# Staging the query weights in the key/value stage, and norms of output tiles as five steps laid between evictions

### What is the reference?

```python
x = x + layernorm(attn(layernorm(x)))      # 8 x 4096 x 1024, float32
x = x + layernorm(ffn(layernorm(x)))

def attn(x):                               # linear attention, 16 heads of 64
    q = elu(x @ Wq + bq) + 1; k = elu(x @ Wk + bk) + 1; v = x @ Wv + bv
    kv = einsum('bhsd,bhse->bhde', k, v)   # over all tokens
    a = einsum('bhsd,bhde->bhse', q, kv)
    return (sigmoid(x @ Wg + bg) * a) @ Wo + bo

def ffn(x):                                # hidden width 4096
    h = bit_linear(x, w1)                  # rows quantised to 8 bits, weights ternary
    h = silu(depthwise_conv1d(h, conv_w, conv_b))    # three taps along the tokens
    return bit_linear(h, w2)
```

### What was edited?

- First stage: Wk and Wv are loaded in eight pieces to eight slots in place of four pieces to two; the small bias and tap loads are issued behind them. Wq is loaded and split into halves during the tiles 26 to 30, in the memory of the ternary output; the first chunk's inputs are loaded there too. TensorE leaves the barrier after the stage and waits for the four evictions of the last tile alone.
- Second stage: the norm of a tile is cut into five steps. The two late tiles of a chunk go through each step together, between the first four query evictions; the evictions of output halves stand singly between the steps of the two early tiles. The transposes of the late tiles stand behind the seventh query product and the second gate product (they stood behind the fourth and the seventh), the first one's eviction behind all eight query evictions.
- End of the second stage: the last output product is ahead of the transposes of the two late tiles; the first two column chunks of the third stage are loaded ahead of the barrier; the last two tiles go through the steps together.
- Third stage: the column maximum takes six pair maxima together at the sixth and ends with three numbers for each column; the output product waits for the two halves of the accumulator one at a time.

```diff
-            for n in range(4):
-                wd, c = (wk_d, wv_d)[n // 2], n % 2
-                if n >= 2:
-                    e.wait_ge(s_wl, 4 * (n - 1))
+            for n in range(8):
+                wd, c = (wk_d, wv_d)[n // 4], n % 4
+                if n >= 4:
+                    e.wait_ge(s_wl, 2 * (n - 3))
...
+                if TERN0 + 17 <= i < TERN0 + 21:
+                    for n in (2 * (i - TERN0 - 17), 2 * (i - TERN0 - 17) + 1):
...
+                        e.dma_start(out=wst1[n % 2], in_=wq_d[n * 128:(n + 1) * 128, :]).then_inc(s_wpl[n % 2], 16)
+                if i == TERN0 + 18:
+                    e.wait_ge(s_q2, 16)
+                    xt_load(0)
...
                     e.wait_ge(s_gmm, 64)
+                    for b in range(2):
+                        e.wait_ge(s_xqs[b], 48)
+                    for b in range(4):
+                        e.wait_ge(s_ivs[b], 32)
+                    chunk_load(0)
+                    chunk_load(1)
                     for n in range(4):
                         e.dma_start(out=w2q[:, 8 * n:8 * (n + 1), :],
...
-            barrier(t, s_b1)
+            for s_read in (s_xth, s_xtl, s_kb, s_vb):
+                t.wait_ge(s_read, NT)
...
-                            if j >= 2 and k == 0 and fo in (3, 6):
-                                quantised_transpose(4 * (j - 2) + (2 if fo == 3 else 3))
+                            if j >= 2 and 8 * k + fo == 6:
+                                quantised_transpose(4 * (j - 2) + 2)
+                            if j >= 2 and 8 * k + fo == 9:
+                                quantised_transpose(4 * (j - 2) + 3)
                 if j >= 1:
-                    if j == NC2:
-                        quantised_transpose(4 * (j - 2) + 2)
-                        quantised_transpose(4 * (j - 2) + 3)
...
+                        if j == NC2 and tl in (1, 2):
+                            quantised_transpose(4 * (j - 2) + 1 + tl)
...
                 if s == 0:
-                    if m >= 1:
-                        t.wait_ge(s_fev, 2 * m)
                     for tl in range(2):
+                        if m >= 1:
+                            t.wait_ge(s_fev, 2 * m - 1 + tl)
...
             for j in range(NC2 + 1):
                 late = 4 * (j - 2) + 2
-                if j >= 2:
-                    tile_chain(late)
+                i0 = 4 * (j - 1)
                 if j < NC2:
                     for fo in range(8):
                         n = 8 * j + fo
                         pp = pr5[(24 * j + fo) % 5]
+                        if j >= 2 and fo < 4:
+                            for stage in ((tile_1,), (tile_2, tile_3), (tile_4,), (tile_5,))[fo]:
+                                stage(late)
+                                stage(late + 1)
...
-                        if j >= 2 and fo == 1:
-                            tile_chain(late + 1)
...
                 if j >= 1:
-                    i0 = 4 * (j - 1)
-                    o_evict(i0)
-                    o_evict(i0 + 1)
-                    tile_chain(i0)
-                    o_evict(i0 + 2)
-                    tile_chain(i0 + 1)
-                    o_evict(i0 + 3)
+                    o_evict(i0, 0)
+                    o_evict(i0, 1)
+                    tile_1(i0)
+                    tile_2(i0)
+                    o_evict(i0 + 1, 0)
+                    o_evict(i0 + 1, 1)
+                    tile_3(i0)
+                    tile_4(i0)
+                    tile_5(i0)
+                    o_evict(i0 + 2, 0)
+                    tile_1(i0 + 1)
+                    tile_2(i0 + 1)
+                    o_evict(i0 + 2, 1)
+                    tile_3(i0 + 1)
+                    tile_4(i0 + 1)
+                    tile_5(i0 + 1)
+                    o_evict(i0 + 3, 0)
+                    o_evict(i0 + 3, 1)
...
+                    if n == 5:
+                        own.wait()
+                        own.done(v.tensor_reduce(out=mf[:, :, 2], in_=mx[:, :, :, :].rearrange("p a t b -> p t a b"),
+                                                 axis=AX.XY, op=OP.max))
+                    if n == 7:
                         own.wait()
                         if r >= 16:
                             v.wait_ge(s_ct, r // 16)
-                        v.tensor_reduce(out=cmx[:, :], in_=mx[:, :, :, :].rearrange("p a t b -> p t a b"),
-                                        axis=AX.XY, op=OP.max).then_inc(s_cm, 1)
+                        v.tensor_reduce(out=cmx[:, :], in_=mf[:, :, :], axis=AX.X, op=OP.max).then_inc(s_cm, 1)
```

More of the change, by code:

```diff
@@ L21 @@
 NC2 = 8
-MEAN0, TERN0 = 0, 10
+TERN0 = 9
 EPS = 1e-5
@@ L116, in build_nc @@
         es0.close()
+        qstage = sb1("qstage", [128, 8, D])
+        qneg = sb1("qneg", [128, DH], BF16)
+        qpos = sb1("qpos", [128, DH], BF16)
+        wqout = sb1("wqout", [128, 2, DH], FP8)
+        wst1 = [wqout[:, n, :].bitcast(F32) for n in range(2)]
         bkB = sb1("bkB", [128, D])
@@ L159, in build_nc @@
         wq_l = sb2("wq_l", [128, 8, D], FP16)
+        xh_b = sb2("xh_b", [128, 4, D], FP16)
+        xl_b = sb2("xl_b", [128, 4, D], FP16)
+        qe = sb2("qe", [128, 2, 512])
+        qf = sb2("qf", [128, 2, 512])
         wg_h = sb2("wg_h", [128, 8, D], FP16)
@@ L227, in build_nc @@
             sem(n) for n in ("s_v", "s_b1", "s_b2", "s_bld", "s_iota", "s_const", "s_zp"))
-        s_wld = [sem("s_wld0"), sem("s_wld1")]
+        s_wld = [sem(f"s_wld{n}") for n in range(8)]
         s_wh, s_wl = sem("s_wh"), sem("s_wl")
@@ L299, in offset, with barrier, xt_load @@
             v.tensor_tensor(out=st[:, 6:7], in0=st[:, 2:3], in1=st[:, 5:6], op=OP.mult).then_inc(s_fac, 1)
-        def barrier(eng, s_bar):
+        def barrier(eng, s_bar, engines):
             eng.drain().then_inc(s_bar, 1)
-            eng.wait_ge(s_bar, 5)
+            eng.wait_ge(s_bar, engines)
         def sync_program(e):
+            def xt_load(j):
+                if j >= 1:
+                    e.wait_ge(s_gmm, 8 * j)
+                else:
+                    e.wait_ge(s_xst[0], 64)
+                    e.wait_ge(s_xst[1], 64)
+                e.dma_start(out=xh_b[:, :, :], in_=xnth_d[4 * j:4 * j + 4].transpose([1, 0, 2])).then_inc(s_xt, 16)
+                e.dma_start(out=xl_b[:, :, :], in_=xntl_d[4 * j:4 * j + 4].transpose([1, 0, 2])).then_inc(s_xt, 16)
             def x_load(i):
@@ L339, in sync_program @@
                     e.dma_start(out=bvB[:], in_=bv_d[None, :].broadcast_to([128, D])).then_inc(s_bld, 16)
[L340 to L348, removed]
+            e.dma_start(out=bqcol[:], in_=bq_d.rearrange("(c p) -> p c", p=128),
+                        allow_slow_non_contiguous=True).then_inc(s_bld, 16)
+            e.dma_start(out=bgcol[:], in_=bg_d.rearrange("(c p) -> p c", p=128),
+                        allow_slow_non_contiguous=True).then_inc(s_bld, 16)
+            for k in range(3):
+                e.dma_start(out=wcol[k][:], in_=cw_d[:, k].rearrange("(s p) -> p s", p=128),
+                            allow_slow_non_contiguous=True).then_inc(s_bld, 16)
+            e.dma_start(out=cbcol[:], in_=cb_d.rearrange("(s p) -> p s", p=128),
+                        allow_slow_non_contiguous=True).then_inc(s_bld, 16)
             x_load(2)
@@ L359, in sync_program @@
                     nq += 1
+                if TERN0 + 17 <= i < TERN0 + 21:
+                    for n in (2 * (i - TERN0 - 17), 2 * (i - TERN0 - 17) + 1):
+                        if n < 2:
+                            e.wait_ge(s_qst[n], 128)
+                        else:
+                            e.wait_ge(s_w2s, n - 1)
+                        e.dma_start(out=wst1[n % 2], in_=wq_d[n * 128:(n + 1) * 128, :]).then_inc(s_wpl[n % 2], 16)
+                if i == TERN0 + 18:
+                    e.wait_ge(s_q2, 16)
+                    xt_load(0)
             for b in range(2):
                 e.wait_ge(s_qld[b], 256)
-                e.wait_ge(s_wld[b], 32)
+                e.wait_ge(s_wpl[b], 64)
+            for n in range(8):
+                e.wait_ge(s_wld[n], 16)
             for b in range(3):
@@ L394, in quantised_store @@
                             in_=amx[:, i % 4, 3:4], allow_slow_non_contiguous=True).then_inc(s_ivs[i % 4], 16)
[L396 to L399, removed]
+            for n in range(8, 12):
                 w_load(n)
@@ L403, in sync_program @@
             xr_load(1)
-            for n in range(8, 24):
+            for n in range(12, 24):
                 w_load(n)
@@ L434, in sync_program @@
                 e.wait_ge(s_ivs[b], 128)
[L435 to L442, removed]
+                e.wait_ge(s_w2ld[b], 64)
+            barrier(e, s_b2, 5)
             def residual_load(m):
@@ L503, in gpsimd_program @@
                 g.wait_ge(s_qst[b], 128)
[L504 to L509, removed]
+            barrier(g, s_b1, 4)
+            for i in range(0, NT, 4):
+                for tl in range(2):
```

(115 more changed lines are left out.)

123 lines of the change are left out of this document (61 added, 62 removed).

### What did one profiled run look like?

The page is one execution under the profiler, slowest core; times in us unless marked ns, Lnnn a source line. Parts: engine busy times, 40 slices in busy tenths (PEclk is TensorE's granted clock), DMA queues, the critical chain, the costliest instruction groups (busy, mean ns, idle before and its releaser), DMA issues.

```text
span 3323.6 us, 47794 instructions; the slowest of 8 cores (3301.4 to 3323.6 us)
## 1 busy us (share of the span) xinstructions
PE 2825.8 (85%) x15788; PEld 1487.8 (45%) x15788; DVE 1872.0 (56%) x3273; ACT 1460.5 (44%) x2089; POOL 562.6 (17%) x618
## 2 busy tenths in 40 slices
PE   3999999997799898989898884527999999999997
PEld 1455555553344343434343432214655555555553
DVE  3445888853432524334342525238888788878872
ACT  3663333331421423233332323124666776767665
POOL 0111222210000000000000000001233343434335
PEclk9999999998899999999998996759999999999999
DMA  8772444411401222223241304960021111112101
GB/s 208 242 232 84 149 165 159 146 39 59 150 26 45 42 50 40 58 32 64 27 72 42 52 13 54 135 71 9 9 68 34 35 42 60 35 35 64 38 27 51
DMA packets 139460, 246.01 MB, mean 74 GB/s; under 512 B 62032, under 2 KB 88656, under 8 KB 137168
## 3 DMA queue, kind: packets, MB, share of 16 engines
q1 hardware_dynamic: 131664, 217.77, 27.2%
q0 software_dynamic: 7552, 25.18, 1.9%
HBM read 175.79 MB, written 67.13 MB: 73 GB/s over the span
## 4 chain that ended last, share of the span: by engine, by line
PE 63%; DVE 14%; ACT 7%; issue 7%; DMA 5%; SPq 3%; POOL 1%; DVEq 1%; ACTq 0%; POOLq 0%
PE pr L644 13%; PE ph L695 10%; PE pk L563 10%; PE pv L563 10%; PE po L666 6%; PE po2a L714 5%; PE po2b L714 5%; DMA xqt<-xqs 2%; DVE mx L1304 1%; DVE ph L1260 1%; PE pkv L612 1%; DVE cmx L1311 1%; ACT ot L850 1%; DVE xr L1160 1%; ACT ot L857 1%
## 5 line engine op out<-in xcount | busy, mean ns | idle before, releaser
L695 PE MATMUL ph<-xqT,w1q_s 128*128 128x258 bf16 x4096 | 552.8, 278 | 61.6 <-DVE Y L1269 39.7
L695 PEld LDWEIGHTS ph<-xqT,w1q_s 128*128 128x128 fp8e4 x4096 | 396.4, 99 | 251.4 <-issue 120.9
L926 ACT ACTIVATE ph<-hb,cbcol,w1col 128x256 f32<-128x256 f32 x512 | 290.1, 567 | 364.7 <-DVE hb L1255 364.2
L294 POOL TENSOR_TENSOR st<-st,cst 128x1 f32<-128x1 f32 x96 | 80.6, 839 | 1749.3 <-DVE st L288 1736.6
L714 PE MATMUL po2a<-w2q_s,hq 128*128 128x512 fp8e4 x1024 | 309.0, 384 | 0.8 <-ACT hq L959 0.8
L714 PE MATMUL po2b<-w2q_s,hq 128*128 128x512 fp8e4 x1024 | 309.5, 384 | 0.0
L529 POOL TENSOR_TENSOR Y<-Y,sc2B 128x512 f32<-128x512 f32 x256 | 287.9, 1157 | 77.4 <-ACT sc2B L979 77.2
L1269 DVE SCALAR_TENSOR_TENSOR Y<-hb,w2col,ph 128x256 f32<-128x256 f32 x512 | 246.8, 482 | 72.2 <-DVE ph L1260 42.9
L1255 DVE TENSOR_TENSOR hb<-ph,invB 128x258 f32<-128x258 f32 x512 | 216.2, 422 | 108.4 <-PE ph L695 105.4
L1147 DVE TENSOR_TENSOR ot<-po,boB 128x512 f32<-128x512 f32 x64 | 42.7, 688 | 394.4 <-PE po L666 392.7
L1260 DVE SCALAR_TENSOR_TENSOR ph<-hb,w0col,ph 128x256 f32<-128x256 f32 x512 | 245.4, 479 | 17.9 <-ACT ph L926 17.7
(11 more groups left out here) (195 smaller groups left out, 4668.8 us busy)
## 6 DMA issues: line engine op xcount, KB each, us to landing
qstage<-w1t SPq DMA_DIRECT2D x16, 2048.0 KB, 10.7
qstage<-w2t SPq DMA_DIRECT2D x16, 2048.0 KB, 10.7
xin<-x SPq DMA_DIRECT2D x32, 512.0 KB, 11.5
xr<-x SPq DMA_DIRECT2D x32, 512.0 KB, 6.3
x<-xr SPq DMA_DIRECT2D x32, 512.0 KB, 10.4
x2in<-x SPq DMA_DIRECT2D x16, 1024.0 KB, 4.9
out<-x2in SPq DMA_DIRECT2D x32, 512.0 KB, 6.1
xqT<-xqt SPq DMA_DIRECT2D x16, 516.0 KB, 4.9
```

What stands on the lines that cost most here:

```text
L695: mm = t.matmul(out=ph[g % 3][:, 0:258], lhsT=w1q[:, c, s * 128:(s + 1) * 128], rhs=xqT[:, k % 2, c, :], start=(c == 0), stop=(c == 7))
L926: a.activation(out=ph[g % 3][:, 0:256], in_=hb[:, g % 4, 1:257], func=AF.Identity, bias=cbcol[:, s:s + 1], scale=wcol[1][:, s:s + 1]).then ...
```

### How fast was the old version?

| | before |
|---|---|
| median of 3 runs | 3321.18 us (3320.03 to 3327.8) |
| profiled execution: its time, its span | 3325.16 us, 3323.6 us |
| spans of the eight cores | 3301.4 to 3323.6 us |
| granted TensorE clock, mean of each core | 0.938 to 0.941 |
| TensorE busy | 2825.8 us (85%) |
| VectorE busy | 1872.0 us (56%) |
| ScalarE busy | 1460.5 us (44%) |
| GpSimd busy | 562.6 us (17%) |

### What was predicted before the run?

It took TensorE's waits as the time to win, with second-stage norm engines nearly the limit: 30 + 60 + 30 + 20 + 4 = 144 us, 3321 - 144 = 3177, said 3180 us; 8 in 10 between 3125 and 3235.

### Did it help?

Faster: a run takes 3.0% less time than it did.

The changed kernel took 3220.6 us in its fastest run, against 3318.6 us for the fastest of before; the ratio is 0.9703, 95% interval 0.9681 to 0.9724, so 3.0% faster. In some executions, here and in the experiments, one die or a pair of cores ran at a lower granted clock; the ratio leaves disturbed executions out, and stage times are read from cores that were not disturbed in that stage.

A forecast was written before the change was run, and what follows sets the result against it.

The forecast's parts named there:

- Staging of Wq and the inputs: First stage: loading Wq and the first inputs during the key/value stage returns TensorE's whole 30.0 us wait for Wq's low halves.
- Norms and evictions in the body of the second stage: Second stage: interleaving norms and evictions returns 60 us of TensorE's 85.3 + 52.9 = 138.2 us waits on transposed-tile and output-half evictions.
- The drain behind the last chunk: End of second stage: earlier last product, last two tiles together and first columns loaded early give 30 us.
- The column maximum: Third stage: ending in a reduction of three numbers per column, not eight, returns 20 us of TensorE's 31.9 us wait.
- The start: Start of the first stage: small loads change places with large ones, counted as 4 us.

### Why was the prediction right, and where its terms were off?

The forecast was 3321 - 144, said as 3180 us (3125 to 3235), and faster; measured was 0.9703 of before, 3220.6 us. The main cause of the gain is the new order of norms and evictions in the second stage: with that order alone put back, for the early and the late tiles of a chunk, its body went from 1116 us to 1190 and 1191 us, the 1190.7 of before. The second cause is the staging of Wq. Of the five terms one was right, one was too small and three were nearly empty. They add to 104 us where 144 were counted, and that the time fell inside the range is partly luck: without the 14.5 us by which one term was too small, 3220.6 + 14.5 = 3235 us would have been the edge of it.

- *Staging of Wq and the inputs: 30 us.* Right. The first query product came at 810.7 us, it had come at 842.4 (29.7 us earlier in the mean of eight cores). In the chain of before the loads of Wq stood from 816.9 to 839.7 us behind the barrier, with the splits behind them. Nearly all is the staging: with TensorE back in the barrier, and Wq still staged, TensorE waited 3.6 us there and started 2 us later.
- *Norms and evictions in the body of the second stage: 60 us of 138.2.* Too small; it gave 74.5. The step that was mis-sized is "the two engines that do the norms are themselves nearly the limit": VectorE was busy for 460.5 us of the body's 1190.7, and ScalarE for 372.5. The chunk was held by the order in which they took their work, not by its amount. The waits of the body fell by 70.6 us. With the early tiles' order put back alone the output product waited 46.6 us again (11.3 after the change) and the body grew by 37 us; with the late tiles' order put back alone the transposes waited 81.5 us (40.0) and the body grew by 30.
- *The drain behind the last chunk: 30 us.* Failed; it took 192.2 us before and 195.5 after in the profiled cores, 186 and 189 in the mean of eight. The step that failed is to count the earlier last product and the norms of the last two tiles together as a gain of time, with "the 8 MB of ternary weights" still "ahead of the last stores". Both did what was said: the last product started 6.7 us into the drain, it had been 40.2, and the time from the issue of the store of tile 27 to the end of the drain fell from 86 to 73 us in the mean of eight cores. But that store was issued 116 us into the drain, where it had been 101. The queue's program issues its work in order, and ahead of this store are the store of tile 26 and the loads of the weights. The transposes of these two late tiles stand behind the second and the third tile of the last product (before, they stood ahead of it; the list of changes puts them behind all of it), so the store of tile 26 was issued 55 us into the drain, where it had been 44. Then come 47 us in which the weights and, now, the first columns are issued (42 for the weights before), then a store that took 12.8 us to land and for which the program waits, and only then the store of tile 27. ScalarE waited 64.1 us for that store to land before it could evict tile 29 (28.4 us was the longest such wait before), and the norms of the last two tiles stood behind that eviction. With those loads issued one chunk earlier and nothing else changed the drain took 131 to 138 us, where it takes 173 to 196.
- *The column maximum: 20 us of 31.9.* Failed; the third stage took 1098.7 us before and 1097.6 after, and the eight cores 1093 to 1098 and 1095 to 1100. TensorE's wait for the maximum fell to 10.7 us, and its wait for a free product buffer rose from 39.7 to 68.8. The step left out is who ends the next wait: the old reduction took 2.29 us, the two new ones take 1.75 and 0.95, so VectorE's work did not shrink (842.3 us of the third stage before, 849.9 after), and VectorE also frees the product buffers; what TensorE no longer waits for the maximum it waits for a buffer. With the old reduction put back the two waits were 32.2 and 40.5 us, and the stage took 1093 to 1095 us on eight cores.
- *The start: 4 us.* Nothing. The second tile's key product started at 91.2 us, it had started at 90.6. The first value product waits less (5.7 us, it was 14.5), but that key product stands, by way of ScalarE, behind the first loads of the ternary weights, which landed at about 81 us both times: the small tap loads that were put behind Wk and Wv are still ahead of them.

In the chain after the change, the queue's issue of loads and the landing of stores in the drain read so (start, us, what):

```profile
1980.71 0.52 SPq L416
...
1986.90 19.31 SPq L434
...
2028.85 12.84 DMA x<-xr
2041.81 0.35 SPq L408
2042.25 21.02 DMA xqt<-xqs
```

The first line is the store of tile 26, the second one of the loads of the first ternary weights, the third the store for which the program waits, and the last the store of tile 27, which landed at 2063.3 us, 82.6 us after that of tile 26 was issued. The last of the loads had landed at 2040.4 us, ahead of the issue of that store: the store was held by its place in the queue's program, not by bytes still under way.

### What carries over to other kernels?

Where engines that are free for more than half of their time hold up TensorE, look at the place of each eviction in their programs, not at their load; putting an eviction that TensorE waits for ahead of the next step of a long chain was worth 37 us here, and the new order of the late tiles (two independent chains side by side, their transposes and evictions later) 30 us. Before a drain is said to shrink, follow the queue's program: bulk loads in front of a small store can hold an engine that never touches the loads, and their earliest place is worth a look (here 54 us, 189 against 135 in the mean of eight cores). A shorter operation in front of one wait is no gain if the same engine, with more work in all, also ends the next wait.

### What did the runs show of the hardware that was not expected?

Not all of a wait that is taken away comes back as time. With the late tiles in the old order TensorE waited 81.5 us for the transposes in six waits, and was busy for 1028.6 us in the body; in the new order it waited 40.0 us in twelve, and was busy for 1039.0 us with the same products. So of 41.5 us only 30 came through. The record of the granted clock shows where the other ten went. On core 5 it was at the lower of its two levels (1.2 GHz) for 100 us of the body in the old order and for 75 us in the new; but TensorE was busy for 39 us of these 100, and for 60 us of these 75. The lower clock is granted for less time in the new order, and more of it falls on products. At that level attention products start 0.43 us apart, at the other 0.22 (core 1 after the change, at 1925 and at 1919 us), so these 21 us more at half the speed are about 11 us of busy time, by estimate. Windows of 50 us show the same. With the late tiles put back, core 5 (length, busy time of each engine, clock, DMA share, GB/s):

```profile
1200.00:1250.00 50.00, 36.06 (x174) 16.64 (x172) 27.89 (x57) 19.27 (x24) 2.19 (x4) 0.86 0.21 53
1250.00:1300.00 50.00, 50.00 (x233) 22.66 (x232) 7.74 (x13) 11.47 (x16) 0.00 (x0) 1.00 0.09 27
```

and after the change, core 5:

```profile
1200.00:1250.00 50.00, 47.40 (x228) 21.71 (x227) 30.92 (x62) 21.87 (x29) 2.19 (x4) 1.00 0.35 64
1250.00:1300.00 50.00, 45.57 (x206) 20.53 (x205) 6.82 (x11) 11.64 (x16) 0.00 (x0) 0.93 0.14 35
```

In the old order the long wait (13.9 us) and the lower clock (0.86 in the mean) fall into one window, and the gates after it run at 1.00, which is the 2.4 GHz level: 233 products. In the new order the queries lose little (their wait is 2.6 us), but the second wait, of 4.4 us, stands among the gates, and their window has a clock of 0.93 and 206 products, in 45.57 us of busy time. TensorE had waited for a few us before it fell. The Trainium skill, page "TensorE: Matmul & The Clock Gate", section "HAM oscillation — how this bites in real kernels", tells of a kernel whose clock falls anew in every wait between its bursts of products. The trace agrees for the second wait, with a granted clock of 0.93 in its window; the first wait left the clock of its window at 1.00.
